# A windowed-attention block in four stages: another form and order for the setup's bias tables, and three loads or copies moved to other queues and places

## What was changed

In the first stage the bias tables are loaded first on ScalarE's queue, each partition in one long run (the large table on 4 x 32 partitions, one group for each head; the small one on 7 partitions, in one transfer, where 56 transfers stood). TensorE turns the large table before it folds the weights, with four PSUM banks in rotation in place of two, and builds the small one by 7 products in place of one. VectorE's fold is split in three parts, after chunks 34, 37 and 41. Ten small vectors are loaded by GpSimd's queue. The second stage's first strip is loaded, and its padding cleared, within the first stage. The second stage's SyncE program ends with the load of the first 1024-token window. In the third stage, ScalarE's queue issues 12 of the 16 copies of the first window's q, SyncE's the other 4. The diff, cut to its core:

```diff
+        tokens = sb("tokens", [P, GT])
+        tokens_in = ctx.enter_context(nc.semaphore("g_tokens_in"))
+        with ExitStack() as early:
+            first = block_buffers(nc, early)
+            with ExitStack() as own:
+                setup_stage(nc, own, x_flat, w, kept, first)
+            with ExitStack() as own:
+                block_stage(nc, own, x_flat, net1, net_flat, kept, first, tokens, tokens_in)
         with ExitStack() as own:
-            setup_stage(nc, own, x_flat, w, kept)
-        with ExitStack() as own:
-            block_stage(nc, own, x_flat, net_flat, kept)
-        with ExitStack() as own:
-            grid_stage(nc, own, net1, net2, inverses, token_rows, kept)
...
+    return dict(strip=sb("strip", [P, STRIP]), xn=sb("xn", [P, 2, wide]),
+                stack=[sb(f"stack{h}", [P, 2, NH, STRIP // 2 + PAD - BT], F16) for h in range(2)],
+                vals=sb("vals", [P, 2, UPS, WPU * 2 * 2 * HD]), probs=sb("probs", [P, 2, PPU, NH, PAD]),
+                x_in=early.enter_context(nc.semaphore("b_x_in")), zeroed=early.enter_context(nc.semaphore("b_zeroed")))
...
-    gbias_in = sb("gbias_in", [GW, NH, GREL, GW])
-    bbias_in = sb("bbias_in", [P, NH, BT])
-    flip_g, flip_b = sb("flip_g", [GW, GW]), sb("flip_b", [P, P])
+    gbias_in = sb("gbias_in", [P, GRUN])
+    bbias_in = sb("bbias_in", [BW, NH, BRUN])
+    flip_g, flip_b = sb("flip_g", [P, GW]), sb("flip_b", [BW, BW, 2, PAD])
...
+            for i in range(NCHUNK):
+                b = i % CHUNKS_IN
+                if i >= CHUNKS_IN:
+                    sp.wait_ge(chunk_used, i - CHUNKS_IN + 1)
+                sp.dma_start(chunk[:, b, :], x_flat[:, i * CHUNK:(i + 1) * CHUNK]).then_inc(chunk_in[b], 16)
+            sp.dma_start(first["strip"][:, :], x_flat[:, 0:STRIP]).then_inc(first["x_in"], 16)
...
+            table = w["g_table"]
+            for h in range(NH):
+                src = bass.AP(table.tensor, h * GREL * GREL, [[1, GW], [1, GRUN]])
+                eng.dma_start(gbias_in[GW * h:GW * (h + 1), :], src).then_inc(gbias_loaded, 16)
+
+            src = bass.AP(w["b_table"].tensor, 0, [[1, BW], [BREL * BREL, NH], [1, BRUN]])
+            eng.dma_start(bbias_in[:, :, :], src).then_inc(bbias_loaded, 16)
...
-            table = w["g_table"]
-            for h in range(NH):
-                src = bass.AP(table.tensor, h * GREL * GREL, [[1, GW], [GREL, GREL], [1, GW]])
-                eng.dma_start(gbias_in[:, h, :, :], src).then_inc(bias_loaded, 16)
-
-            eng.wait_ge(bias_zero, 1)
-            table = w["b_table"]
-            for par in range(2):
-                for i in range(BW):
-                    for h in range(NH):
-                        src = bass.AP(table.tensor, h * BREL * BREL + (BW - 1 - i) * BREL,
-                                      [[1, BW], [BREL, BW], [1, BW]])
-                        dst = bbias_in[PAD * par + BW * i:PAD * par + BW * (i + 1), h, :]
-                        eng.dma_start(dst.rearrange("p (a b) -> p a b", a=BW), src).then_inc(bias_loaded, 16)
...
-                h, e = n // (GSPAN // PIECE_ROWS), n % (GSPAN // PIECE_ROWS) * PIECE_ROWS
+                h, e = n % NH, n // NH * PIECE_ROWS
                 eng.wait_ge(reordered, n + 1)
-                eng.activation(gbias[:, h, e:e + PIECE_ROWS, :], ps[:, n % 2, 0:PIECE_ROWS * GW],
+                eng.activation(gbias[:, h, e:e + PIECE_ROWS, :], ps[:, BIAS_BANKS[h], 0:PIECE_ROWS * GW],
                                ACT.Copy, scale=-1.0).then_inc(bias_kept, 1)
...
+                    pool.dma_start(dst, src).then_inc(vecs_loaded, 16)
+                    n += 1
+            assert n == N_VECS
+            zeroed = first["zeroed"]
+            pool.memset(first["probs"][:, :, :, :, :], 0.0).then_inc(zeroed, 1)
+            pool.memset(first["vals"][:, 0, :, :], 0.0).then_inc(zeroed, 1)
+            pool.memset(first["vals"][:, 1, :, :], 0.0).then_inc(zeroed, 1)
+            pool.memset(first["xn"][:, :, STRIP:], 0.0).then_inc(zeroed, 1)
+            for half in range(2):
+                pool.memset(first["stack"][half][:, 0, :, STRIP // 2:], 0.0).then_inc(zeroed, 1)
...
+            t.wait_ge(gbias_loaded, 16 * NH)
+            for n in range(BIAS_PIECES):
+                h, e = n % NH, n // NH * PIECE_ROWS
+                if n >= NH:
+                    t.wait_ge(bias_kept, n - NH + 1)
+                rows = gbias_in[GW * h:GW * (h + 1), :]
+                for a in range(RPT):
+
+                    at = e + RPT - 1 - a
+                    piece = bass.AP(rows.tensor, rows.offset + at * GREL, [list(rows.ap[0]), [GREL, PIECE_ROWS], [1, GW]])
+                    mm = t.matmul(ps[GW * a:GW * (a + 1), BIAS_BANKS[h], 0:PIECE_ROWS * GW],
+                                  flip_g[GW * h:GW * (h + 1), :], piece, start=True, stop=True)
+                mm.then_inc(reordered, 1)
+            t.wait_ge(bias_kept, BIAS_PIECES)
             t.wait_ge(loaded, 16 * N_LOADS)
+            t.wait_ge(vecs_loaded, 16 * N_VECS)
...
-            t.wait_ge(made, 10 + len(FLIPS_B))
-            t.wait_ge(bias_loaded, 16 * NH * (1 + 2 * BW))
-            for n in range(BIAS_PIECES):
-                if n >= 2:
-                    t.wait_ge(bias_kept, n - 1)
-                h, e = n // (GSPAN // PIECE_ROWS), n % (GSPAN // PIECE_ROWS) * PIECE_ROWS
-                for a in range(RPT):
-
-                    at = e + RPT - 1 - a
-                    mm = t.matmul(ps[GW * a:GW * (a + 1), n % 2, 0:PIECE_ROWS * GW], flip_g[:, :],
-                                  gbias_in[:, h, at:at + PIECE_ROWS, :].rearrange("p e j -> p (e j)"),
-                                  start=True, stop=True)
-                mm.then_inc(reordered, 1)
-            t.wait_ge(bias_kept, BIAS_PIECES - 1)
-            t.matmul(ps[:, BIAS_PIECES % 2, 0:NH * BT], flip_b[:, :], bbias_in[:, :, :].rearrange("p h m -> p (h m)"),
-                     start=True, stop=True).then_inc(reordered, 1)
+            t.wait_ge(bbias_loaded, 16)
+            band = bbias_in[:, :, :]
+            for i in range(BW):
+
+                rows = bass.AP(band.tensor, band.offset + (BW - 1 - i) * BREL,
+                               [list(band.ap[0]), list(band.ap[1]), [BREL, BW], [1, BW]])
+                mm = t.matmul(ps[:, BIAS_BANKS[0], 0:NH * BT], flip_b[:, i, :, :].rearrange("p a c -> p (a c)"), rows,
+                              start=(i == 0), stop=(i == BW - 1))
+            mm.then_inc(reordered, 1)
...
+            take_stats(0, FOLD_AT[0])
             v.wait_ge(made, 9)
             v.wait_ge(loaded, 16 * N_LOADS)
+            v.wait_ge(vecs_loaded, 16 * N_VECS)
             link(v.tensor_scalar(center[:, :], ident[:, :], -1.0 / P, None, ALU.add))
+            take_stats(FOLD_AT[0], FOLD_AT[1])
...
+            take_stats(FOLD_AT[1], FOLD_AT[2])
...
-            take_stats(groups // 2, groups)
+            take_stats(FOLD_AT[2], NCHUNK)
...
-N_LOADS = 18
+N_LOADS = 8
+N_VECS = 10
+FOLD_AT = (34, 37, 41)
 PIECE_ROWS = 15
 BIAS_PIECES = NH * GSPAN // PIECE_ROWS
-FLIPS_B = [PAD * par + BW * i for par in range(2) for i in range(BW)]
+BIAS_BANKS = (0, 1, 6, 7)
...
-    for h in range(NH):
+    for h in heads:
...
+FILL_HEADS = 1
+
+
+def load_tokens(sp, net1, tokens, w, tokens_in):
+
+    for g in range(P // SQUARE):
+        first = ((w // GN_) * GW * HW + (w % GN_) * GW) * P + g * SQUARE
+        src = bass.AP(net1.tensor, first, [[P, GW], [HW * P, GW], [1, SQUARE]])
+        sp.dma_start(tokens[g * SQUARE:(g + 1) * SQUARE, :].rearrange("i (t j) -> i t j", j=SQUARE), src
+                     ).then_inc(tokens_in, 16)
...
-            load(0)
             over(sp, body)
             for p in range(2):
                 sp.wait_ge(stored[p], 16 * (NSTRIP // 2))
+            load_tokens(sp, net1, tokens, 0, tokens_in)
...
-            g.memset(probs[:, :, :, :, :], 0.0).then_inc(zeroed, 1)
-            g.memset(vals[:, 0, :, :], 0.0).then_inc(zeroed, 1)
-            g.memset(vals[:, 1, :, :], 0.0).then_inc(zeroed, 1)
-            g.memset(xn[:, :, STRIP:WIDE], 0.0).then_inc(zeroed, 1)
-            g.memset(stack[0][:, 0, :, HS:], 0.0).then_inc(zeroed, 1)
-            g.memset(stack[1][:, 0, :, HS:], 0.0).then_inc(zeroed, 1)
...
                     sp.wait_ge(split_done, split_count("q", 1, w + 1))
-                    restack(sp, qstack[1 - p], qh, ql, slice(0, GT), Q_COPIES, q_stacked)
-
-            load(0)
+                    restack(sp, qstack[1 - p], qh, ql, slice(0, GT), Q_COPIES, q_stacked,
+                            range(NH) if there(w, NWIN) else range(FILL_HEADS))
...
+                        if w == -1 and kind == "v" and half == 0:
+
+                            a.wait_ge(split_done, split_count("q", 1, 0))
+                            restack(a, qstack[0], qh, ql, slice(0, GT), Q_COPIES, q_stacked, range(FILL_HEADS, NH))
```

More of the change, by code:

```diff
@@ L52 @@
 BREL = 2 * BW - 1
+BRUN = (BREL - 1) * BREL + BW
 GW = 32
@@ L64 @@
 RPT = P // GW
+GRUN = GREL * (GREL - 1) + GW
```

(115 more changed lines are left out.)

## What the kernel has to compute

```
x = x + _L0_conv_ref(_gn(x), ...)         # _gn: 32 groups of 4 channels, mean and variance over all pixels

def mha(x, qkv_w, proj_w, proj_b, rel_table, rel_idx):
    ...
    attn = jnp.einsum('bhnd,bhmd->bhnm', q, k) * hd ** 0.5
    bias = rel_table[rel_idx.reshape(-1)].reshape(N, N, NUM_HEAD).transpose(2, 0, 1)
    attn = jax.nn.softmax(attn + bias[None], axis=-1)
    ...
def tblock(x, ...):
    net = layernorm(mha(x, ...) + x, ln_g, ln_b)
    return (net @ fc1_w.T + fc1_b) @ fc2_w.T + fc2_b + net
# forward: window_partition(7, 7) -> tblock -> back to the image -> window_partition(32, 32) -> tblock -> back
```

## Where the time went without the edit

| | |
|---|---|
| time, median of 3 | 4829.82 us (4829.61 to 4832.43) |
| the profiled execution | 4830.43 us, its span 4828.8 us |
| granted TensorE clock, mean | 0.97 |
| busy: TensorE, VectorE, ScalarE, GpSimd | 4531.3, 4075.5, 3786.0, 1294.6 us |
| moved by DMA | 499.98 MB |
| first stage | about 0 to 120 us |
| second stage | about 120 to 1139 us |
| third and last stage | from about 1139 us |
| in 0 to 160 us: SyncE's queue, ScalarE's queue | 30.21 MB, 2.69 MB |

### Profiler output for the unedited kernel

How to read it: one execution, slowest core, us unless ns; L and a number is a source line. 1 busy time by engine, 2 the same in 40 slices (tenths; PEclk the granted TensorE clock), 3 DMA queues, 4 the chain that set the end, 5 groups by cost and what they waited for, 6 DMA issues and landing times. The chain is left out here.

```text
span 4828.8 us, 121617 instructions
## 1 busy us (share of the span) xinstructions
PE 4531.3 (94%) x46974; PEld 3154.3 (65%) x46974; DVE 4075.5 (84%) x6656; ACT 3786.0 (78%) x6727; POOL 1294.6 (27%) x968
## 2 busy tenths in 40 slices
PE   2899999996999999999999999999999999999934
PEld 1577777774666666666666666666666666666623
DVE  5688888884988899899989889998898898898923
ACT  0577777774888888888888888888888888888844
POOL 0455555552222122122212222221222122122100
PEclk7899999997999999999999999999999999999976
DMA  7566666662222222222222222222222222222168
GB/s 235 138 162 160 163 162 161 162 155 72 68 70 69 64 70 72 70 68 69 71 66 69 72 70 65 71 70 69 71 69 69 66 69 73 69 67 71 52 288 362
DMA packets 501725, 499.98 MB, mean 104 GB/s; under 512 B 283612, under 2 KB 402472, under 8 KB 498472
## 3 DMA queue, kind: packets, MB, share of 16 engines
q1 hardware_dynamic: 483752, 438.19, 34.0%
q10 hardware_dynamic: 16400, 28.38, 1.6%
q0 software_dynamic: 1008, 25.69, 1.3%
HBM read 208.21 MB, written 78.27 MB: 59 GB/s over the span
## 5 line engine op out<-in xcount | busy, mean ns | idle before, releaser
L1203 DVE CUSTOM_DVE_ANT_0 g_probs<-g_s_ps,gbias 128x1024 f32<-128x1024 f32 x1568 | 1903.4, 1214 | 28.8 <-PE g_s_ps L1058 26.4
L1141 ACT ACTIVATE g_probs<-g_probs,row_min 128x1024 f32<-128x1024 f32 x1568 | 1796.6, 1146 | 18.9 <-DVE row_min L1203 17.9
L1038 PEld LDWEIGHTS g_t_ps<-ident,g_probs 128*128 128x128 f32 x12544 | 1401.9, 141 | 419.6 <-issue 289.3
L1038 PE MATMUL g_t_ps<-ident,g_probs 128*128 128x128 f32 x12544 | 1672.4, 276 | 0.4 <-ACT g_probs L1141 0.2
L1192 DVE COPY g_probs_t<-g_t_ps 128x512 f32<-128x512 f32 x1568 | 1076.8, 687 | 336.8 <-PE g_t_ps L1038 333.9
L1132 ACT ACTIVATE g_probs_t<-g_t_ps 128x512 f32<-128x512 f32 x1568 | 933.5, 595 | 461.0 <-PE g_t_ps L1038 458.2
L1058 PE MATMUL g_s_ps<-g_kstack,g_qstack 128*128 128x512 f16 x3136 | 934.3, 380 | 15.2 <-DMA g_qstack<-g_ql 14.6
L1081 PE MATMUL g_o_ps<-g_probs_t,g_vals 128*32 128x256 f32 x12544 | 838.8, 385 | 0.4 <-DVE g_probs_t L1192 0.4
L1081 PEld LDWEIGHTS g_o_ps<-g_probs_t,g_vals 128*32 128x32 f32 x12544 | 327.9, 109 | 466.0 <-issue 268.4
L1254 POOL TENSOR_SCALAR fin<-g_y,out_b_g 128x512 f32<-128x512 f32 x98 | 153.5, 1566 | 807.9 <-issue 791.0
L1058 PEld LDWEIGHTS g_s_ps<-g_kstack,g_qstack 128*128 128x128 f16 x3136 | 306.9, 98 | 34.7 <-DMA g_qstack<-g_ql 14.9
(11 more groups left out here) (149 smaller groups left out, 5557.5 us busy)
## 6 DMA issues: line engine op xcount, KB each, us to landing
stack<-parts SPq DMA_DIRECT2D x1024, 98.0 KB, 2.3
chunk<-in_x SPq DMA_DIRECT2D x49, 512.0 KB, 8.2
strip<-in_x SPq DMA_DIRECT2D x32, 784.0 KB, 7.4
net<-done_strip SPq DMA_DIRECT2D x32, 784.0 KB, 4.4
tokens<-net SPq DMA_DIRECT2D x196, 128.0 KB, 2.8
g_kstack<-g_kh SPq DMA_DIRECT2D x392, 64.0 KB, 2.0
g_kstack<-g_kl SPq DMA_DIRECT2D x392, 64.0 KB, 2.0
g_qstack<-g_qh SPq DMA_DIRECT2D x392, 64.0 KB, 2.0
```

The lines of the kernel that those rows point to most:

```text
L1038: mm = t.transpose(t_ps[:, k, m * P:(m + 1) * P], probs[:, u % BUFS, at:at + P], c["ident"][:, :])
L1141: a.activation(of, of, ACT.Exp, bias=row_min[:, u % BUFS:u % BUFS + 1], scale=-1.0, accum_out=row_sum[:, v % 2, u:u + 1]).then_inc(exp_don ...
L1203: v_.tensor_tensor_reduce(probs[:, s % BUFS, :], s_ps[:, b, :], c["gbias"][:, h, at:at + GW, :].rearrange("p r c -> p (r c)"), 1.0, 3.0e38 ...
```

## On the chip

Change in run time: -0.79%.

| | before | after |
|---|---|---|
| time, median of 4 | 4830.35 us (4829.61 to 4832.43) | 4791.59 us (4788.3 to 4798.16) |
| ratio | | 0.9921, 95% interval 0.9904 to 0.9938 |
| span of the profiled execution | 4828.8 us | 4790.0 us |
| statistics' aggregate ended | 93.4 us | 92.7 us |
| `gn_shift`, the first stage's last result | 120.0 us | 95.9 us |

The kernel is faster by 38.8 us, 0.8%. The milestones split that: 24.1 us up to `gn_shift`, 8.9 us at the second stage's head, -2.6 us within the second stage (it got longer), 0.1 us between second and third, 7.3 us at the third stage's head, 1.0 us in all the rest. The sum is 38.8 us.

A forecast was written before the change was run, and what follows sets the result against it. The prediction took the 49-window loop to fill most of the time unchanged, with savings at three seams where pipelines stand empty: 30 + 9 + 1 + 6.5 = 46.5 us less, so 4783 us, range 4774 to 4795.

The forecast's parts named there:

- The other two seams: Heads of the second and third stages, where pipelines stood empty: 9 us and 6.5 us less forecast.
- Tables turned first, so that the 24 us wait goes: End of first stage: tables turned while statistics still run, so VectorE's 24.15 us idle behind TensorE's bias products goes.
- Statistics end at 86.5 us: First stage: statistics, which ended at 93.4 us, end at 86.5 us, from 75 us of transfers and little slack.
- the first stage's term: First stage: its end, with a 3 us tail, comes at 90 us against 120, 30 us less.
- Strip and padding ready: Second stage's head: first operation no longer stands 9.48 us behind GpSimd's clearing, 9 us less.
- Tokens loaded before the engines meet: Between second and third stage: tokens no longer wait for the engines to meet; about 1 us of 3.84 us goes.
- Two queues for q: Third stage's head: twelve q copies on ScalarE's queue start near 1159 us, last out at 1166.7, 6.5 us sooner.
- The way to a much longer time that the forecast named: 49-window loop: shifted buffers or first window's new order cost 2 us per window, 4881 us; slower by over 0.2%: 0.01.

## Review

### Why the prediction was nearly right, and where it missed

Forecast were 46.5 us less and 4783 us; measured were 38.8 us less and 4791.6 us, inside the range of 4774 to 4795. Of the 7.7 us between them, 5.9 us lie in the first stage and 2.6 us in a second stage that got longer; the other parts balance to within 1 us.

**Main cause of the outcome.** Of the 38.8 us, 24.1 us come from the first stage, and these hang on the small bias table. Its 56 transfers of 1.3 KB stood last in ScalarE's queue and went out from 48 to 82 us; TensorE, which waits for both tables before it turns either, started at 90.5 us, and VectorE then waited 24.15 us for it. With the small table in one transfer and everything else as before, the kernel took 4806.3 us, 24.0 us less, and `gn_shift`, the first stage's last result, was ready at 93.6 us in place of 120.0 us. The other two seams give the rest: 8.9 us at the head of the second stage, where the strip and the cleared padding are now ready, and 7.3 us at the head of the third, where two queues copy q.

**Tables turned first, so that the 24 us wait goes: the amount right, the named means not.** The forecast gave it to the new order on TensorE. With the large table turned after the weight folds as before, and the rest of the change in place, the kernel took 4791.8 us, as with the change. The order made no difference, and the large table's long runs added nothing to what the small table in one transfer had brought. That the amount came true is in part luck: the forecast names the order and not the 56 transfers. The order might have done it too, had the 56 transfers stayed and TensorE not waited for them; no run shows it.

**Statistics end at 86.5 us: wrong, 92.7 us.** This is the step that failed, and it made the first stage's term 30 us where 24.1 us were measured. The forecast saw rightly that the chunks paused near 44 us behind full buffers while VectorE stood at the fold: SyncE's queue waited 18.6 us there. That pause did go, and with it 12.7 us of VectorE's waits. But the forecast put tables and weights in at 390 GB/s, as if it did not matter when and how they come. Before, the large table's short packets had passed in that very pause, from 44 to 52 us, where they held up no chunk. Now its 2 MB of long runs stood in front of the chunks and went to 32 partitions a load: each packet took 1.17 us, all of them 8.8 us of the 16 engines, where 390 GB/s would have made it 5.2 us, and the chunks' own packets beside them took 0.31 us instead of 0.16 us. The first 20 us moved 4.22 MB where they had moved 6.81 MB before; at 390 GB/s the difference is 6.6 us (an estimate). VectorE waited 23.1 us for chunks in place of 9.8 us. With as many bytes in one load to all 128 partitions, from one series (the table then holds shifted values), a packet took 0.59 us, VectorE waited 18.8 us, and the statistics ended 4.3 us earlier, at 88.4 us. The 1.9 us from there to 86.5 us are not traced. The large table loaded in short pieces behind the weights, as before, and only the small one changed, had its statistics' end at 90.4 us.

**Strip and padding ready: 9 us, measured 8.9 us.** With only the first stage's tables, order, folds and small vectors changed, the second stage's first operation still waited 9.48 us for GpSimd's clearing.

**Tokens loaded before the engines meet: 1 us, measured 0.1 us.** The loads of the first tokens were issued 3.4 us after the last output was made, where it was 3.9 us before, and took 5.0 us to be turned, in place of 4.7 us. The transfer out of the last strip, for which SyncE's queue waited 3.0 us in both, is most of the gap.

**Two queues for q: 6.5 us, measured 7.3 us.** The stretch from the first tokens turned to the first product went from 32.0 us to 24.7 us; with the copies on one queue again it was 30.8 us, so 6.1 us are the queue's own and 1.2 us differ between traces without it. The forecast took the last copy to be out by 1173 us; it was out at 1174.2 us.

**Not forecast: the second stage grew by 2.6 us.** Nothing of its loop was changed. From its first operation to the start of its last output, eight traces (before, after and six variants) show 1004.1, 1006.7, 1008.3, 1007.0, 1006.2, 1009.4, 1010.8 and 1011.0 us, in no order with when it began; the kernel before is the lowest of them. What varies there was not settled. It is enough to hide a 4 us gain in the first stage: with the one load from one series the kernel took 4791.8 us, the time of the change. The way to a much longer time that the forecast named, a slower 49-window loop, did not come: from the first product to the end it took 3653.1 us before and 3652.1 us after.

### What to carry to other kernels

When an engine waits for several loads, look up which is the last to be issued and when: a tiny load cut into 56 transfers behind a busy queue held this kernel for 24 us, and one transfer with a few more products cured it. Read the rate of transfers beside the busy share and beside each queue's own share: from 44 to 52 us before, the engines were full of slow short packets while the chunks stood still behind full buffers. The large table that passed in this pause held up no chunk, and in front of them it did. Look at a long load's destination and source pattern before its run length: with the table in 15,752-byte runs to 32 partitions, in front of the chunks, the statistics ended at 92.7 us, and with 128-byte pieces in the pause and the small table in one transfer at 90.4 us; with one long-run load whose source was a series of 4 times 32 the kernel took 29.5 us more.

### What the runs showed of the hardware that I had not expected

- Packets of 15,752 bytes took 1.17 us in loads to 32 partitions each, and 0.59 us in one load to 128 partitions. While the former ran, the chunk loads beside them slowed too: their 4,096-byte packets took 0.31 us in place of 0.16 us (medians), with 211 GB/s in all over the first 20 us. Partitions reached are not the whole of it: in one load to 128 partitions whose source was a series of 4 times 32 a packet took 1.04 us.
- That load, of the same bytes, landed near 49 us in place of 18 us and cost the kernel 29.5 us; for most of 20 us no more than two or three tenths of the engines' time were busy.
- Turning the large table took 1.6 us a piece (25.82 us for 16) with two PSUM banks and all pieces on the same 32 partitions of the operand, and 0.63 us (2.51 us for four) with the pieces on four groups of partitions and four banks; the two were not tried apart.
